# Reading inverse-transformed rows back for two steps at once in a Fourier-layer kernel

### What is the reference?

```python
def _spectral_conv(x, w):
    B, Cin, H, W = x.shape
    x_ft = jnp.fft.rfft2(x, norm='ortho')
    out = jnp.einsum('bixy,ioxy->boxy', x_ft[:, :, :M1, :M2], w.astype(x_ft.dtype))   # M1 = M2 = 20
    out_ft = jnp.zeros((B, w.shape[1], H, W // 2 + 1), dtype=x_ft.dtype)
    out_ft = out_ft.at[:, :, :M1, :M2].set(out)
    return jnp.fft.irfft2(out_ft, s=(H, W), norm='ortho')

x = coords @ fc0_w + fc0_b
x = jnp.transpose(x, (0, 3, 1, 2))
for sw, cw, cb in ((sw0, cw0, cb0), (sw1, cw1, cb1), (sw2, cw2, cb2), (sw3, cw3, cb3)):
    x1 = _spectral_conv(x, sw)
    x2 = jnp.einsum('bchw,oc->bohw', x, cw) + cb[None, :, None, None]
    x = _gelu(x1 + x2)
...
h = jnp.concatenate([h, txt], axis=1)
h = h + attention(layernorm(h))
h = h + mixture_of_experts(layernorm(h))
```

### What was edited?

The row order of `v_rows` and of the matrix `i2_mat` is changed to suit the new reads. Step 0 is still read alone, into 16 and 8 partitions. Steps 1 and 2, and steps 3 and 4, are read as pairs, each pair by three reads of 16 partitions (high and low of the pair, and the high parts again), and the pair's reads are issued when both writes have landed. The write of a step becomes two writes from all 128 partitions, one with the high parts, one with the low. TensorE waits for one count of all 8 reads instead of two counts of 10. The bytes are the same.

```diff
+def row_of(k, part, j):
+
+    if k == 0:
+        return 80 + j if part == 2 else KYS * (2 * KYB * part + j)
+    pair, j = (k - 1) // 2, 2 * KYB * ((k - 1) % 2) + j
+    return 88 + 2 * j + pair if part == 2 else KYS * j + 1 + 2 * pair + part
+
+
 def transforms():
 
     root = np.sqrt(float(S))
@@ -86,12 +94,18 @@
     part = np.arange(128)[:, None]
     places = np.concatenate([part % QB == np.arange(QB), part // CIN == np.arange(QB)], axis=1)
     i1 = i1.reshape(2 * M1, 128)
-    i2 = i2.reshape(2, KYB, KYS, S).transpose(1, 0, 2, 3).reshape(2 * M2, S)
+    i2 = i2.reshape(2, KYB, KYS, S).transpose(2, 1, 0, 3).reshape(KYS, 2 * KYB, S)
+    i2_high, i2_low = split16(i2)
+    i2_rows = np.zeros((3 * 2 * M2, S), np.float32)
+    for k in range(KYS):
+        for j in range(2 * KYB):
+            i2_rows[[row_of(k, s, j) for s in range(2)]] = i2_high[k, j]
+            i2_rows[row_of(k, 2, j)] = i2_low[k, j]
     stack = lambda m: np.concatenate([split16(m)[0], split16(m)[0], split16(m)[1]])
     both = lambda m: np.concatenate(split16(m), axis=1)
     return {
         "f1_mat": f1_mat.reshape(128, 2 * TJ).astype(np.float32), "f2_mat": both(f2).astype(np.float32),
-        "i1_mat": stack(i1).astype(np.float32), "i2_mat": stack(i2).astype(np.float32),
+        "i1_mat": stack(i1).astype(np.float32), "i2_mat": i2_rows,
         "identity": np.eye(128, dtype=np.float32), "places": places.astype(np.float32),
     }
 
@@ -154,7 +168,10 @@
         w_halves = [t.rearrange("p (k s n) -> p k s n", k=KYS, s=2) for t in
                     (pixT[:, :, :, :, :].rearrange("p c u h b -> p (c u h b)")[:, 0:2 * WL], mixw[:, 3:5, :, :, :].rearrange("p k s x n -> p (k s x n)")[:, 0:2 * WL])]
 
-        v_dram = scratch.rearrange("k a b y h n -> k (a b y h n)").rearrange("k (s y r h n) -> k s y r h n", s=2, y=KYB, r=2, h=S)
+        v_dram_rows = scratch.rearrange("k a b y h n -> (k a b y) (h n)")
+        v_dram_first = v_dram_rows[0:16, :].rearrange("(s y r) (h n) -> s y r h n", s=2, y=KYB, h=S)
+        v_dram_pairs = v_dram_rows[16:80, :].rearrange("(t s k y r) (h n) -> t k s y r h n", t=2, s=2, k=2, y=KYB, h=S)
+        v_dram = [v_dram_first, *(v_dram_pairs[t, k, :, :, :, :, :] for t in range(2) for k in range(2))]
 
         psum = ctx.enter_context(nc.psum_tensor("psum", [128, 4096], F32))
 
@@ -194,7 +211,7 @@
         v_high = sem("v_high")
         v_low = sem("v_low")
         v_out_written = [sem("v_out_written0"), sem("v_out_written1")]
-        v_moved = [sem("v_moved0"), sem("v_moved1")]
+        v_moved = sem("v_moved")
         sum_made = sem("sum_made")
         gelu_made = sem("gelu_made")
         act_high = sem("act_high")
@@ -221,7 +238,7 @@
         TURNS = 8 * 2 * PASSES
         HIGHS = PASSES * HCH // 2
         CASTS = CHUNKS + HIGHS
-        MOVES = 16 * 2
+        MOVES = 16 * 8
         STEPS_H = 8 * GQ
         LAG_H = 2
 
@@ -289,11 +306,11 @@
 
         def wait_written(eng, p, k):
 
-            eng.wait_ge(v_out_written[k % 2], p * ((3, 2)[k % 2] * 16) + (k // 2 + 1) * 16)
-
-        def wait_moved(eng, p, k):
-
-            eng.wait_ge(v_moved[k % 2], p * ((3, 2)[k % 2] * MOVES) + (k // 2 + 1) * MOVES)
+            eng.wait_ge(v_out_written[k % 2], p * ((3, 2)[k % 2] * 32) + (k // 2 + 1) * 32)
+
+        def wait_moved(eng, p):
+
+            eng.wait_ge(v_moved, p * MOVES + MOVES)
 
         @block.sync
         def _(sp):
@@ -362,15 +379,22 @@
                         if k < KYS:
                             wait_apart(sp, v_high, p * (2 * KYS) + 2 * k + 2, sp_passed)
                             sp.wait_ge(v_low, p * (2 * KYS) + 2 * k + 2 + FIRST)
-                            sp.dma_start(v_dram[k, :, :, :, :, :].rearrange("s y r h n -> (r h) (s y) n"),
-                                         v_out[:, k % 2, :, :, :].rearrange("p s y n -> p (s y) n")).then_inc(v_out_written[k % 2], 16)
+                            for s in range(2):
+                                sp.dma_start(v_dram[k][s, :, :, :, :].rearrange("y r h n -> (r h) y n"), v_out[:, k % 2, s, :, :]).then_inc(v_out_written[k % 2], 16)
                         k = step - READ_LAG
                         if k >= 0:
-                            wait_written(sp, p, k)
-                            sp.dma_start(v_rows[k:80:KYS, :, :].rearrange("p h n -> p (h n)"),
-                                         v_dram[k, :, :, :, :, :].rearrange("s y r h n -> (s y r) (h n)")).then_inc(v_moved[k % 2], 16)
-                            sp.dma_start(v_rows[80 + k:120:KYS, :, :].rearrange("p h n -> p (h n)"),
-                                         v_dram[k, 0, :, :, :, :].rearrange("y r h n -> (y r) (h n)")).then_inc(v_moved[k % 2], 16)
+                            if k == 0:
+                                wait_written(sp, p, k)
+                                sp.dma_start(v_rows[0:80:KYS, :, :].rearrange("p h n -> p (h n)"), v_dram_rows[0:16, :]).then_inc(v_moved, 16)
+                                sp.dma_start(v_rows[80:88, :, :].rearrange("p h n -> p (h n)"), v_dram_rows[0:8, :]).then_inc(v_moved, 16)
+                            elif k % 2 == 0:
+                                at = 16 * (k - 1)
+                                wait_written(sp, p, k - 1)
+                                sp.sem_inc(sp_passed, 1)
+                                wait_written(sp, p, k)
+                                for part, r in enumerate((slice(k - 1, 80, KYS), slice(k, 80, KYS), slice(87 + k // 2, 118 + k // 2, 2))):
+                                    src = v_dram_rows[at + 16 * (part % 2):at + 16 * (part % 2) + 16, :]
+                                    sp.dma_start(v_rows[r, :, :].rearrange("p h n -> p (h n)"), src).then_inc(v_moved, 16)
 
             def group(g, last=False):
                 for q in range(2, GQ):
@@ -728,8 +752,7 @@
                         at = 16 * (n % 4) + 8 * u
                         three(bank(banks + u), [conv_hl[:, half, s, :] for s in range(2)], [act_hl[:, q, at:at + 8, s, :] for s in range(2)], True, False)
                     if n == 0:
-                        wait_moved(pe, p, KYS - 1)
-                        wait_moved(pe, p, KYS - 2)
+                        wait_moved(pe, p)
                     for r in range(16):
                         last = nc.tensor.matmul(bank(banks + r // 8)[:, S * (r % 8):S * (r % 8 + 1)],
                                                 v_rows[:, 16 * (n % 4) + r, 128 * (n // 4):128 * (n // 4 + 1)], i2_hl[:, :],
```

### Where does the old version spend its time?

How to read it: one execution, slowest core, us unless ns; L and a number is a source line. 1 busy time by engine, 2 the same in 40 slices (tenths; PEclk the granted TensorE clock), 3 DMA queues, 4 the chain that set the end, 5 groups by cost and what they waited for, 6 DMA issues and landing times. The chain is left out here.

```text
span 3437.7 us, 99677 instructions
## 1 busy us (share of the span) xinstructions
PE 2639.5 (77%) x40740; PEld 1904.3 (55%) x40740; DVE 2067.7 (60%) x3491; ACT 1820.0 (53%) x2909; POOL 279.4 (8%) x278
## 2 busy tenths in 40 slices
PE   4897988889798888878888887888546656756666
PEld 1675775467676536767753676765334434433443
DVE  4565666656565665656665565656556566566555
ACT  3465666546565654656665465656414344444435
POOL 1000000000000000000000000000003223222325
PEclk9999988789898877989897898988768667767767
DMA  6345472235547223454722355372100000000000
GB/s 179 87 104 154 93 173 80 24 87 107 152 92 173 79 23 89 102 157 91 173 80 28 83 110 151 90 165 87 34 4 1 8 9 1 7 9 8 1 4 8
DMA packets 614640, 267.01 MB, mean 78 GB/s; under 512 B 441582, under 2 KB 608742, under 8 KB 609126
## 3 DMA queue, kind: packets, MB, share of 16 engines
q1 hardware_dynamic: 614182, 260.42, 31.8%
HBM read 166.57 MB, written 93.80 MB: 76 GB/s over the span
## 5 line engine op out<-in xcount | busy, mean ns | idle before, releaser
L573 DVE TENSOR_TENSOR act_hl<-act,act_hl 128x1024 f16<-128x1024 f32 x320 | 392.1, 1225 | 81.8 <-ACT act L418 75.2
L697 PE MATMUL psum<-f_hl,pixT 128*128 128x40 f16 x8192 | 275.8, 187 | 160.5 <-DVE rows L590 73.1
L669 PE MATMUL psum<-act_hl,conv_hl 128*128 128x512 f16 x1536 | 380.9, 384 | 0.7 <-issue 0.7
L697 PEld LDWEIGHTS psum<-f_hl,pixT 128*128 128x128 f16 x8192 | 252.3, 101 | 193.0 <-issue 98.9
L678 PE MATMUL psum<-ident,act_hl 128*128 128x128 f16 x4096 | 317.4, 232 | 19.6 <-DVE pixT L577 19.6
L590 DVE TENSOR_TENSOR rows<-psum,rows 128x320 f16<-128x320 f32 x512 | 231.2, 485 | 160.6 <-ACT rows L426 158.6
L426 ACT ACTIVATE rows<-psum 128x320 f16<-128x320 f32 x512 | 207.9, 449 | 212.1 <-PE psum L697 207.3
L418 ACT ACTIVATE act<-psum,bias 128x1024 f32<-128x1024 f32 x256 | 274.3, 1111 | 63.9 <-PE psum L734 63.8
L1283 POOL TENSOR_TENSOR eg_hl<-eg,eg_hl 128x384 f16<-128x384 f32 x256 | 239.7, 937 | 658.6 <-ACT eg_hl L1323 656.2
L623 DVE TENSOR_TENSOR v_out<-psum,v_out 128x512 f16<-128x512 f32 x320 | 206.1, 686 | 135.5 <-ACT v_out L466 135.4
L678 PEld LDWEIGHTS psum<-ident,act_hl 128*128 128x128 f16 x4096 | 260.7, 105 | 35.3 <-DVE pixT L577 26.2
(11 more groups left out here) (202 smaller groups left out, 4822.5 us busy)
## 6 DMA issues: line engine op xcount, KB each, us to landing
scratch_dram<-v_out SPq DMA_DIRECT2D x160, 512.0 KB, 4.0
v_rows<-scratch_dram SPq DMA_DIRECT2D x160, 512.0 KB
v_rows<-scratch_dram SPq DMA_DIRECT2D x160, 256.0 KB
mixw<-split_weights_dram SPq DMA_DIRECT2D x64, 240.0 KB, 5.9
mixw<-split_weights_dram SPq DMA_DIRECT2D x64, 160.0 KB, 5.6
act_hl<-in_sw_dram SPq DMA_DIRECT2D x4, 1600.0 KB, 9.2
split_weights_dram<-pixT SPq DMA_DIRECT2D x2, 1600.0 KB, 11.3
split_weights_dram<-mixw SPq DMA_DIRECT2D x2, 1600.0 KB, 5.8
```

The source lines that it names most:

```text
L573: nc.vector.tensor_tensor(act_chunk(1, at), act_whole(n), act_chunk(0, at), ALU.subtract).then_inc(act_low, 1)
L669: last = nc.tensor.matmul(out, weights[a], data[b], start=start and n == 0, stop=stop and n == 2)
L697: last = nc.tensor.matmul(rows_bank(t)[:, TJ * j:TJ * (j + 1)], whole, f1_hl[:, s, :], start=s == 0, stop=s == 1)
```

### What were the times without the change?

| what | us |
|---|---|
| three runs, median | 3435.65 |
| the profiled execution | 3439.49 |
| its span | 3437.7 |
| TensorE busy (matmuls) | 2639.5 (77%) |
| VectorE busy | 2067.7 (60%) |
| ScalarE busy | 1820.0 (53%) |
| mean granted TensorE clock | 0.826 of full speed |

### What happened to the run time?

Slower: a run takes 3.7% more time than it did.

The changed kernel takes 3558.72 us (median of 4 runs, 3555.72 to 3577.95) against 3437.08 us of the kernel before in the same comparison. The ratio is 1.0372, with a 95% interval of 1.0298 to 1.0445: slower by 3.7%, about 122 us. The profiled execution took 3558.86 us.

What follows compares the result with a forecast made beforehand. It took TensorE, ScalarE and VectorE to bound most of a pass and DMA its end. Issue idle (16 us), the v_out wait (10 us) and 1 or 2 us of v_rows waits gave 27 us off: 3409 us, range 3365 to 3460.

Steps and rivals of the forecast that it cites:

- the change leaves the bytes of a pass as they are: DMA of each pass: 2.56 MB written and 3.84 MB read stay the same under the change.
- the named way to the other side: Burst at a pass's end: paired reads pile 3 MB behind the last write, ending 1.5 us later; 3484 us; slower 0.20.
- The gain from width: Reads of steps after the first: removes 8-partition reads of 32 KB each, which can occupy only part of the engines.
- unbalanced tail: Last reads of a burst: about 9 us for 768 KB, where 268 GB/s needs 2.9 us; a balanced tail ends sooner.
- the writes to land sooner: Writes in a pass: step 1's reads no longer precede step 4's write, so writes land sooner.
- a third of ScalarE's 30.5 us wait for a `v_out` buffer: ScalarE's wait for a buffer of v_out: a third of 30.5 us, 10 us, comes off.
- The path: End of a pass: the DMA bounds the kernel, and TensorE idles because instructions arrive late behind the burst.
- a sixth of it: Idle time ahead of TensorE's weight loads: a sixth of 98.9 us, 16 us, comes off.

### Why was the prediction wrong?

The prediction was 3409 us (3365 to 3460) with slower by over 1% at one in five; the kernel took 3558.72 us, 3.7% slower.

**The main cause, which the prediction did not price, is the placement of the rows in `v_rows`.** The changed row order puts step 0's second read on 8 neighbouring partitions (80 to 87) and each pair's third read on every 2nd partition of 88 to 119. With this placement of the 8-row reads alone put into the old kernel, and nothing else changed, it took 3537.28 us against 3431.99 us, ratio 1.0284 (1.0224 to 1.0344). The failed step is "the change leaves the bytes of a pass as they are": the prediction counted the bytes, found them equal, and put the new destination partitions at nothing without a reason. The durations of the DMA packets (one packet is one partition's row) show that the transfers themselves became slower. The 8 rows of step 0, 32 KB each, took 1.87 us on partitions 80, 85, ... 115 and 3.77 us on 80 to 87. From the first start to the last end this read took 4.6 us in the changed kernel instead of 2.5 us. With this read moved to 80 to 87 and the 8-row reads of steps 1 to 4 on every 4th partition, the old kernel took 3475.46 us against 3433.09 us, 1.2% more. On every 2nd partition the packets of steps 1 to 4 lengthened too, from 1.75 us to 1.91 us in the mean, and the time rose by some 63 us more.

How far this carries over to the changed kernel is known in part. There the same placement costs by another way: put alone into the old kernel it lengthened the Fourier part by 95 us, 41 of them waits of TensorE for `v_rows`, while the changed kernel has no more of these waits than before (10.6 and 10.7 us). Every 7th partition for the reads of 16, in the changed kernel, took 3518.01 us instead of 3558.72 us, so 41 of the 122 us go by that; the read of 8 rows side by side stayed in it and was not tried elsewhere.

The Trainium skill, page "SBUF — State Buffer", section "Door 1: The DMA port swizzle", says that the partitions are spread over 16 ports in groups of four, and that DMA bandwidth depends on how many ports the partitions reach. By its table 80 to 83 are one port and 84 to 87 another, so 8 rows share two ports, four rows each, where 80, 85, ... 115 lie on seven, of which only one gets two rows (80 and 115). Its 27.2 GB/s per port would give, as an estimate, 4.8 us for 4 rows of 32.8 KB on a port and 2.4 us for two; measured from first start to last end were 4.5 to 4.7 us in the kernels that place the read side by side, and 2.5 us in the kernel before. The traces agree. By the same table each port gets two rows in the reads on every 2nd partition and one in those on every 4th; no trace shows ports as such.

**The lateness was the named way to the other side, and it is real but not the main cause.** The prediction said that reads piled behind the last write would make the burst denser and 1.5 us longer, and priced it at 3484 us. With only the late reads put into the old kernel (the reads of steps 1 and 3 held back until steps 2 and 4 are written) it took 3477.35 us against 3432.51 us (ratio 1.0121, 1.0067 to 1.0175), and the burst, from the first write's start to the last read's end, grew from 28.9 to 30.9 us. The size was nearly right, in part by luck: the prediction put all of it on instructions that come late, but of the 46 us by which the Fourier part grew, 12 were such idle time, 9 waits for `v_rows` and 16 longer busy time. Lateness and placement together took 3603.52 us against 3431.99 us, 172 us more, where 45 and 105 us add up to 150; the intervals don't tell the two apart.

**The gain from width had the right sign.** The prediction held that 8-row reads use only part of the engines and that wider reads would end the tail sooner. The changed kernel (ratio 1.0372, 1.0298 to 1.0445) seems about 1% faster than the kernel with late reads, new placement and the old widths (1.0480, 1.0422 to 1.0537; the intervals overlap a little), and its burst is 32.0 instead of 35.0 us. In the packets the difference in width is plain: from 1051.0 to 1052.0 us, where the kernel before runs an 8-row read alone, 8.0 read packets are in flight, and from 1052.5 to 1061.0 us in the changed kernel 16.0. The page "DMA: Bandwidth & Descriptors" of the Trainium skill, section "Why a DMA increments its semaphore by 16 and not by 1", has a rule for the number of engines by which a copy of 8 rows runs on the 8 lowest-numbered engines. The 8.0 packets agree with that, though the profile here does not name engines. The gain is less than the two losses. The prediction's sign for an unbalanced tail was weaker than it looked: it read 9 us for the last 768 KB, but the packets of these reads started only 3 us after their issue, at 877.7 us, behind the reads of the step before.

**Only the last write landed sooner, and it gained nothing.** The prediction expected the writes to land sooner, since step 1's reads no longer stand in front of step 4's write, and booked a third of ScalarE's 30.5 us wait for a `v_out` buffer as a gain. Counted from the first write's start, step 4's write did land sooner, after 17.8 instead of 19.0 us (15.2 us with only the late reads), but step 3's landed later, after 14.3 instead of 13.2 us, behind the slow read of step 0 (15.3 us with the placement alone), and those of steps 0 to 2 hardly moved. The wait became 42.6 us. With the writes split and the old reads it was 38.6 us, and that kernel took 3438.8 us against 3432.51 us (ratio 1.0005, 0.9975 to 1.0034): the split of the writes costs nothing that can be measured. TensorE's own wait for `v_out` is 57.5 instead of 45.8 us in the changed kernel (53.6 us with the split alone), so the 10 us that were booked as a gain came out as some 12 us of further waiting.

**The path was read rightly, the direction was not.** The prediction read TensorE's unexplained idle time at the end of a pass as instructions that arrive late behind the DMA burst, and took a sixth of it off. (Its reading of the burst as 71 to 96% busy left out 915 to 918 us, where the share was 1.30.) The idle time grew instead: TensorE's idle time ahead of matmuls that no event explains, summed over the Fourier part, is 67 us before, 79 us with late reads, 82 us with the placement, 121 us with both and 125 us in the changed kernel. All in all TensorE idles 70 us more there and is busy 49 us longer at a mean granted clock of 0.85 instead of 0.87, which is the 119 us. That it is instructions arriving late the traces bear out: they hold the packets of the instruction queue (`q8`, 16 KB each) too, about one in 8 us, and every such idle stretch of over 1 us, 19 in the kernel before and 35 in the changed one, ends 1.2 to 1.8 us after one of these packets has landed, where by chance some 3 in 10 would end within 2 us; all but three lie in or within 8 us behind a pass's reads. In a pass of the kernel before such packets landed at 921.2 and 927.7 us, and TensorE went on at 922.9 and 928.9 us. How the 32 KB packets hold the instruction packets up is an inference; once started, these took about as long in a burst as elsewhere (1.16 and 1.12 us in the changed kernel), so a delay would lie ahead of their start. No run tested it by itself.

Open is how the every-7th placement of the wide reads would do with step 0's 8 rows spread as well: in the changed kernel with every 7th partition (3518.01 us, ratio 1.0236) they still lay side by side, and their packets took 3.82 us. Open is also why that kernel, whose burst of 30.1 us is shorter than the 30.9 us of the late reads alone, is 41 us slower than the kernel with only the late reads: the length of the burst doesn't order these kernels.

### What carries over to other kernels?

When a change reorders the destination partitions of a DMA, price it like a change of bytes: here 8 rows on neighbouring partitions took twice as long (3.77 instead of 1.87 us per packet), and the write queued behind them landed later. Where the row order is free, as it is when the rows only meet a matrix whose rows can be permuted, spread each read over the whole partition range first (for the reads of 16 this won back 41 us here), and merge or widen reads after that. Compare the queue's busy share before and after at equal bytes; a share that rises shows slower transfers before any timeline is read. It is a first sign and no measure: the kernel at 34.8% took 3603.52 us, the one at 36.0% took 3558.72 us.

### What did the runs show that was not expected?

- Where one 8-row read per pass is put, 256 KB of the 6.4 MB that a pass writes and reads, is worth about 42 us of 3433 us, as far as the spreading of the others from every 5th to every 4th partition costs nothing.
- Issuing the reads in pairs alone lengthens the packets: with late reads and the old partitions, the packets of steps 1 to 4 took 1.97 us instead of 1.62 us, though bytes and partitions were the same. That it is the deeper queue is a guess.
- TensorE lost time without waiting for the data: in the changed kernel the matmuls' recorded waits for `v_rows` are 10.6 us, as much as before (10.7 us), while the longer busy time at a lower granted clock (49 us) and the unexplained idle time (58 us) make up 107 of the 119 us.
